# Reordering the opening of a fused block kernel: x tiles between the first weights, eight half products open at once

## The diff under test

The loads of x tiles 4 to 7 come between the first weight pieces rather than behind eight of them. The tiles are normed in pairs: the even one on VectorE, the odd one on ScalarE (before: tiles 0 to 3 on VectorE, 4 to 7 on ScalarE), all eight ahead of the end of the first half product. The first half products of all eight tiles are opened and advanced as the weight sums come, then the second halves in the same way; each open product keeps its PSUM bank, and a bank is given to the entry that finds it longest unused among those not held. The bias is added in column halves (xh). Of the weight sums, 0, 1 and 5 are GpSimd's (before: 4 and 5). All transposes of chunks 0 and 1 are copied out by ScalarE. The loads of tiles 8 to 11 and the stores of the tiles 0 to 7 sit later in the list of chunk 0, and the broadcasts of two bias rows come last before q.

```diff
@@ -96,6 +96,7 @@
 ON_POOL = (17, 19, 21, 23)
+SUM_ON_POOL = (0, 1, 5)
 def ffn_order(l, i):
@@ -117,8 +118,8 @@
 def a_order():
-    o = [("ld", n) for n in range(4)] + [("bl", 0)] + [("wl", j) for j in range(8)]
-    o += [("ld", n) for n in range(4, 8)] + [("wl", j) for j in range(8, 14)]
+    o = [("ld", n) for n in range(4)] + [("bl", 0), ("wl", 0), ("wl", 1), ("ld", 4), ("ld", 5), ("wl", 2), ("wl", 3)]
+    o += [("ld", 6), ("ld", 7)] + [("wl", j) for j in range(4, 14)]
     cast = list(range(16, 40))
     def one_cast():
@@ -130,56 +131,79 @@
         o.extend([("ws", j)] + [("wl", k) for k in range(40) if WPREV[k] == 2 * j or WPREV[k] == 2 * j + 1])
-    o += [("br", 0), ("bb", 0, 0), ("bb", 0, 1), ("st", 0), ("rt", 0, 0), ("bc0", 0)]
-    for n in range(4):
-        if n < 3:
-            o += [("st", n + 1), ("rt", 0, n + 1)]
-        else:
-            ws(0)
-        o += [("a", 0, n), ("xf", 0, n), ("t", 0, n)]
+    def some(tiles, h, upto):
+        o.extend(("pt", ("f", 0, n, h), upto) for n in tiles)
+
+    first, second = range(4), range(4, 8)
+
+    def pair(n):
+        for t in (n, n + 1):
+            o.extend([("st", t), ("rt", 0, t)])
+            if t == n and n:
+                o.append(("t", 0, n - 1))
+        o.extend([("a", 0, n), ("a", 0, n + 1), ("t", 0, n), ("xh", n, 0), ("xh", n + 1, 0)])
+
+    o += [("br", 0), ("bb", 0, 0), ("bb", 0, 1)]
+    pair(0)
+    o.append(("bc0", 0))
+    ws(0)
+    pair(2)
+    o += [("t", 0, 3), ("ga", 0, 0)]
+    some(first, 0, 2)
     ws(1)
-    o.append(("ga", 0, 0))
-    o += [("pt", ("f", 0, n, 0), 4) for n in range(4)]
+    for t in (4, 5):
+        o += [("st", t), ("rt", 0, t)]
+    o += [("a", 0, 4), ("a", 0, 5), ("t", 0, 4), ("xh", 4, 0), ("xh", 5, 0), ("t", 0, 5), ("gb", 0, 0)]
+    some((4, 5), 0, 2)
+    some(first, 0, 4)
+    some((4, 5), 0, 4)
+    for t in (6, 7):
+        o += [("st", t), ("rt", 0, t)]
+    o += [("a", 0, 6), ("a", 0, 7), ("t", 0, 6), ("xh", 6, 0), ("xh", 7, 0), ("t", 0, 7), ("br", 1), ("br", 2)]
     ws(2)
-    o += [("pt", ("f", 0, n, 0), 6) for n in range(4)]
-    o.append(("gb", 0, 0))
+    some(range(6), 0, 6)
+    o.append(("ga", 0, 1))
+    some((6, 7), 0, 6)
     ws(3)
-    o += [("br", 1), ("br", 2)]
-    for n in range(4):
-        o += [("st", n + 4), ("rt", 0, n + 4), ("a", 0, n + 4)]
-        if n:
-            o.append(("f", 0, n - 1, 0))
+    o.append(("gb", 0, 1))
+    o += [("pt", ("f", 0, n, 0), 8) for n in range(8)]
+    o += [("xh", n, 1) for n in range(4)]
     ws(4)
-    o.append(("xf", 0, 4))
     ws(5)
-    o += [("xf", 0, 5), ("f", 0, 3, 0), ("t", 0, 4), ("t", 0, 5), ("xf", 0, 6), ("t", 0, 6), ("xf", 0, 7), ("t", 0, 7)]
-    o += [("s1", n, 0) for n in range(4)] + [("ga", 0, 1)]
-    o += [("bb", r, h) for r in (1, 2) for h in range(2)]
-    o += [("gb", 0, 1)] + [("f", 0, n, 0) for n in range(4, 8)]
-    o += [("pt", ("f", 0, n, 1), 4) for n in range(4)]
+    o += [("f", 0, n, 0) for n in range(8)]
+    o += [("xh", n, 1) for n in range(4, 8)]
+    some(first, 1, 2)
+    some(second, 1, 2)
+    some(first, 1, 4)
+    some(second, 1, 4)
     ws(6)
-    o += [("pt", ("f", 0, n, 1), 6) for n in range(4)]
+    o += [("s1", n, 0) for n in range(4)]
+    some(first, 1, 6)
     ws(7)
+    some(first, 1, 8)
+    some(second, 1, 8)
     for n in range(4):
         o += [("f", 0, n, 1), ("s1", n, 1), ("rt", 1, n)]
-        one_cast()
         if n < 3:
             o.append(("a", 1, n))
+        if n:
             one_cast()
-    o += [("f", 0, 4, 1), ("f", 0, 5, 1), ("t", 1, 0), ("t", 1, 1), ("a", 1, 3)]
+            one_cast()
+    o += [("t", 1, 0), ("t", 1, 1), ("a", 1, 3)]
     one_cast()
-    o += [("f", 0, 6, 1), ("t", 1, 2), ("t", 1, 3), ("f", 0, 7, 1)]
+    o += [("f", 0, 4, 1), ("t", 1, 2), ("f", 0, 5, 1), ("t", 1, 3)]
     one_cast()
+    o += [("f", 0, 6, 1), ("f", 0, 7, 1)] + [("bb", r, h) for r in (1, 2) for h in range(2)]
     for i in range(NCHUNK):
         aux = {k: [] for k in range(24)}
         if i == 0:
             for t in range(4):
                 aux[t] += [("s1", 4 + t, 0), ("s1", 4 + t, 1)]
                 aux[6 + t] += [("a", 1, 4 + t), ("t", 1, 4 + t)]
-                aux[12 + t].append(("ld", 8 + t))
+                aux[20 + t].append(("ld", 8 + t))
             aux[4].append(("r", 1, 1))
             for n in range(8):
-                aux[2 + n].append(("sx", 0, n))
+                aux[10 + n].append(("sx", 0, n))
         elif i == 1:
             for t in range(4):
                 aux[4 + t].append(("st", 8 + t))
@@ -469,9 +493,11 @@
 EARLY = [0] * 8
 _uses = [0] * 8
 _banks = (5, 6, 7, 0, 1, 2, 3, 4)
-_turn = 0
-for _e in ORDER:
-    if _e[0] == "pt":
+_taken = {_b: _n - 8 for _n, _b in enumerate(_banks)}
+_held = {}
+for _n, _e in enumerate(ORDER):
+    _open = _e[0] == "pt"
+    if _open:
         _e = _e[1]
     if _e == ("qd", 0):
         EARLY = list(_uses)
@@ -482,16 +508,21 @@
         for _q in valued(_e[1]):
             if is_first_diag(_q):
                 _e = ("bc", QUADS[_q][4])
+                _open = True
     if _e[0] in ("bb", "t", "ga", "f", "q", "k", "v", "n", "b2", "bc", "p") and not by_dma(_e) and _e not in SHARED:
-        _b = _banks[_turn % len(_banks)]
-        _turn += 1
+        _b = min((b for b in _banks if b not in _held.values()), key=lambda b: _taken[b])
+        _taken[_b] = _n
         SHARED[_e] = (_b, _uses[_b])
         _uses[_b] += 1
+    if _open:
+        _held[_e] = SHARED[_e][0]
+    else:
+        _held.pop(_e, None)
 ATTENDED = {_e for _e in ORDER[ORDER.index(("oe", NUNIT - 1)):] if _e in SHARED}
-ON_DVE = {("t", 0, 4), ("t", 0, 5)} | {("t", 1, _n) for _n in range(4)}
-
-ON_ACT = {("a", 0, _n) for _n in range(4, 8)} | {("a", 1, _n) for _n in range(3)}
+ON_DVE = {("t", 1, _n) for _n in range(4)}
+
+ON_ACT = {("a", 0, _n) for _n in range(1, 8, 2)} | {("a", 1, _n) for _n in range(3)}
 XNUSE = {}
@@ -771,9 +803,11 @@
         def summed(e, j):
-            e.wait_ge(v_ws, j + 1 - 2 * (j > 5) - (j - 3) * (3 < j < 6))
-            if j > 3:
-                e.wait_ge(g_ws, min(2, j - 3))
+            m = sum(p <= j for p in SUM_ON_POOL)
+            if j + 1 - m:
+                e.wait_ge(v_ws, j + 1 - m)
+            if m:
+                e.wait_ge(g_ws, m)
         def sum_pieces(e, j):
@@ -858,9 +892,9 @@
             const(e.memset(GE[:, :, :], 0.0))
             assert n == G_CONST
-            def add_bias(x, b):
-
-                for f in range(0, D, 256):
+            def add_bias(x, b, columns=D):
+
+                for f in range(0, columns, 256):
                     i = e.tensor_tensor(x[:, f:f + 256], x[:, f:f + 256], b[:, f:f + 256], ALU.add)
                 return i
@@ -871,9 +905,15 @@
                     read_out(e, ("bb", 0, 1))
                     e.wait_ge(v_a[l], m + 1)
                     add_bias(xtile(l, m), BF).then_inc(g_b[l], 1)
+                elif en[0] == "xh":
+                    m, h = en[1], en[2]
+                    f = slice(512 * h, 512 * h + 512)
+                    read_out(e, ("bb", 0, h))
+                    e.wait_ge(v_a[0], m + 1)
+                    add_bias(xtile(0, m)[:, f], BF[:, f], 512).then_inc(g_bh[h], 1)
                 elif en[0] == "wc" and en[1] in ON_POOL:
                     cast_piece(e, en[1], e.tensor_copy).then_inc(g_wc, 1)
-                elif en in (("ws", 4), ("ws", 5)):
+                elif en[0] == "ws" and en[1] in SUM_ON_POOL:
                     sum_pieces(e, en[1]).then_inc(g_ws, 1)
                 elif en[0] == "xb":
                     m = en[1]
@@ -1125,6 +1165,8 @@
                     i, t = divmod(n, 4)
                 if kind == "v" and n == 0 and h == 0 and not begin:
                     cast(e, 39)
+                if kind == "f" and en[1] == 0 and 4 <= n < 8 and h == 0 and not begin:
+                    transposed(e, ("t", 0, n))
                 if kind == "p" and not begin:
                     if t == 0 and h == 0:
                         e.wait_ge(d_ol[i % 2], 16 * (i // 2 + 1))
@@ -1148,7 +1190,7 @@
                         a = WQKV[:, w, dc, hp * 128:(hp + 1) * 128]
                         b = XT2[:, i % 2, dc, :]
                     m = e.matmul(sbank(en), a, b, start=(dc == 0), stop=(dc == DCN - 1))
-                if upto == DCN:
+                if begin < DCN == upto:
                     was_filled(m, en)
             for en in ORDER:
@@ -1241,7 +1283,7 @@
                 elif kind == "s1":
                     read_out(e, ("f", 0) + en[1:])
                     half_stats(1, en[1], en[2])
-                elif kind == "ws" and en[1] not in (4, 5):
+                elif kind == "ws" and en[1] not in SUM_ON_POOL:
                     sum_pieces(e, en[1]).then_inc(v_ws, 1)
                 elif kind == "t" and en in ON_DVE:
                     filled(e, en)
@@ -1277,7 +1319,10 @@
                     l, n, h = en[1], en[2], en[3]
                     x = xtile(2 * l, n)[:, h * 512:(h + 1) * 512]
```

(6 more changed lines are left out.)

## The computation

```python
x = x + 0.5 * ffn(layernorm(x))       # same weights as in the last line
x = x + attn(layernorm(x))            # 16 heads of 64, causal, biases bq, bk, bv, bp
x = x + 0.5 * ffn(layernorm(x))
# ffn: scores = softmax(xf @ W_gate) over 7 gates; top 2, normed to sum 1
#      experts go by position and share W_expert, capacity holds all tokens
#      out = xf @ W_shared.T + sum_of_top2 * (xf @ W_expert.T) + bias
```

## Baseline

| what | before |
|---|---|
| time, median of 3 runs | 1199.82 us (1197.13 to 1200.55) |
| the profiled execution's own time | 1197.53 us |
| its span, slowest core (all cores) | 1196.0 us (1184.5 to 1196.0) |
| TensorE busy with matmuls | 1117.4 us (93%) |
| VectorE / ScalarE / GpSimd busy | 877.2 / 734.4 / 596.5 us |
| chain that ended last | TensorE 70%, VectorE 12%, issue 7%, DMA 4%, ScalarE 3% |
| TensorE busy in the first 180 us | 146.21 us |

### Its profile

The page is one execution under the profiler, slowest core; times in us unless marked ns, Lnnn a source line. Parts: engine busy times, 40 slices in busy tenths (PEclk is TensorE's granted clock), DMA queues, the critical chain, the costliest instruction groups (busy, mean ns, idle before and its releaser), DMA issues.

```text
span 1196.0 us, 30204 instructions; the slowest of 8 cores (1184.5 to 1196.0 us)
## 1 busy us (share of the span) xinstructions
PE 1117.4 (93%) x9102; PEld 435.0 (36%) x9102; DVE 877.2 (73%) x1462; ACT 734.4 (61%) x937; POOL 596.5 (50%) x789
## 2 busy tenths in 40 slices
PE   4789998998999999999989999999889999999997
PEld 2333333333333333333333333333333333333343
DVE  5675678777687678877867755658787787888865
ACT  3353144656676677677757777767667676776711
POOL 5624565257045515804540654745492764738362
PEclk9799999998999999999999999999999999999999
DMA  9989668795365548537543754645574766856142
GB/s 283 326 262 305 173 143 189 214 245 138 99 168 174 136 142 219 136 106 164 172 112 125 167 155 139 196 132 203 135 214 121 220 165 203 178 171 215 37 154 89
DMA packets 206771, 207.03 MB, mean 173 GB/s; under 512 B 127251, under 2 KB 171795, under 8 KB 206614
## 3 DMA queue, kind: packets, MB, share of 16 engines
q1 hardware_dynamic: 198560, 200.85, 60.1%
q10 hardware_dynamic: 8054, 4.25, 1.3%
HBM read 117.23 MB, written 66.85 MB: 154 GB/s over the span
## 4 chain that ended last, share of the span: by engine, by line
PE 70%; DVE 12%; issue 7%; DMA 4%; ACT 3%; SPq 2%; POOL 1%; DVEq 1%; ACTq 0%; POOLq 0%
PE PS L1150 44%; PE PS L1049 10%; PE PS L1072 10%; PE PS L1098 3%; DVE BNS L1226 2%; DVE XN L1254 2%; PE PS L1091 2%; DMA ATT<-wte 1%; DVE PSB L1346 1%; DVE QKS L1296 1%; SPq L981 1%; DMA XT<-XN 1%; DVE XC L1281 1%; DMA XC<-x 1%; DMA qd<-QKS 1%
## 5 line engine op out<-in xcount | busy, mean ns | idle before, releaser
L1462 ACT ACTIVATE PT<-PS,MB 128x1024 bf16<-128x1024 f32 (+3 forms) x428 | 406.9, 991 | 174.4 <-PE PS L1049 169.7
L894 POOL TENSOR_TENSOR SQ<-QKS 128x256 bf16<-128x256 bf16 x256 | 185.5, 746 | 226.5 <-DVE QKS L1296 194.8
L1462 ACT ACTIVATE ATT<-PS,MB 128x1024 bf16<-128x1024 f32 x212 | 196.9, 968 | 96.3 <-PE PS L1049 96.3
L1150 PE MATMUL PS<-XT,WQKV 128*128 128x512 bf16 x1024 | 244.6, 383 | 3.6 <-ACT WQKV L804 2.0
L1150 PE MATMUL PS<-WF,XT 128*128 128x512 bf16 x1024 | 247.3, 387 | 0.1
L908 POOL TENSOR_TENSOR OTT<-OS,RR 128x256 bf16<-128x256 f32 x124 | 96.4, 798 | 211.2 <-ACT RR L1473 199.9
L864 POOL TENSOR_TENSOR XC<-XC,BF 128x256 f32<-128x256 f32 x192 | 153.2, 828 | 90.9 <-DVE XN L1254 90.9
L1049 PE MATMUL PS<-ATT 64*128 64x512 bf16 (+3 forms) x1280 | 185.3, 352 | 12.3 <-ACT PT L1462 7.9
L1150 PEld LDWEIGHTS PS<-WF,XT 128*128 128x128 bf16 x1024 | 92.7, 99 | 130.2 <-issue 37.9
L1150 PEld LDWEIGHTS PS<-XT,WQKV 128*128 128x128 bf16 x1024 | 91.0, 98 | 133.7 <-issue 40.8
L1150 PE MATMUL PS<-WQKV,XT 128*128 128x512 bf16 x512 | 124.8, 381 | 6.0 <-DVE VST L1307 4.8
(11 more groups left out here) (105 smaller groups left out, 1212.5 us busy)
## 6 DMA issues: line engine op xcount, KB each, us to landing
XC<-x SPq DMA_DIRECT2D x30, 512.0 KB, 7.0
x1d<-XC SPq DMA_DIRECT2D x30, 512.0 KB, 5.5
XC<-x1d SPq DMA_DIRECT2D x18, 512.0 KB, 6.0
out<-XC SPq DMA_DIRECT2D x18, 512.0 KB, 3.8
ATT<-qd SPq DMA_DIRECT2D x64, 128.0 KB, 3.0
ATT<-kd SPq DMA_DIRECT2D x16, 512.0 KB, 4.9
ATT<-vd SPq DMA_DIRECT2D x16, 512.0 KB, 5.7
od<-OTT SPq DMA_DIRECT2D x62, 128.0 KB, 3.0
```

The source lines that it names most:

```text
L894: i = e.tensor_tensor(SQ[:, m % 8, f], q[:, f], q[:, f], ALU.mult)
L1150: m = e.matmul(sbank(en), a, b, start=(dc == 0), stop=(dc == DCN - 1))
L1462: e.activation(ptile(k)[:, 2 * m:2 * m + 2, off:512], PS[:, S_BANK + 2 * m:S_BANK + 2 * m + 2, off:512], AF.Exp, bias=MB[:, u // HPN, hp % ...
```

## Timing with the edit

New time over old: 1.0035, so close to no change.

The changed kernel takes 1203.15 us (median of 9 runs), the kernel before 1198.55 us (median of 9 runs); the ratio is 1.0035 with a 95% interval of 1.0023 to 1.0048. It is slower by 0.35%, where 1188 us was predicted.

What follows compares the result with a forecast made beforehand. The prediction took the opening to be bound by the weights' landing, with later stages bound by TensorE. q 10 to 15 us earlier and 1 to 2 us off ahead of k summed to about 12 us: 1188 us, range 1181 to 1198.

Steps and rivals of the forecast that it cites:

- The hole in the FFN products goes: Opening: TensorE, nearly still from 32 to 44.7 us while tiles 4 to 7 are normed, would lose that gap.
- q at 60 to 65 us: End of the opening: the first q product would begin at 60 to 65 us, 10 to 15 us earlier.
- the term of 15 us: After loads land at about 42 us: last step, evictions, second norm and four transposes may take 15 us more.
- k still waits for a ScalarE cast, 1 to 2 us off: Ahead of k: the wait for a ScalarE cast, 2.00 us before, stays, with 1 to 2 us taken off.
- Landing of Wq, Wk and Wv over full queues: Opening: DMA at 330 to 337 GB/s remains the limit; Wq cast at about 60 us, Wk and Wv behind it.
- Later stages keep the shift: After the opening: later stages are bound by TensorE and keep the earlier start, about 12 us in sum.
- The way to slower: Opening: first sums, 2.35 us each on GpSimd, delay products at low clock; q about 78 us, 1203 us; slower 0.07.

## Review

### Why the prediction was wrong

Two steps failed. The forecast gain of about 12 us hung on q beginning 10 to 15 us earlier; it began 2.4 us earlier on the mean, because half of the FFN matmuls were still to be done when the prediction thought the FFN nearly over. And the wait ahead of k, for which 1 to 2 us were taken off, became longer instead, together with the one ahead of v; that made the kernel slower and not merely no faster.

The main cause of the measured outcome, slower than before, is one weight cast. The new order has eight of the 24 casts ahead of the first q product, the old one nine, and behind that ScalarE does one cast per product, each after the store of that product. So the last Wk cast moved behind the last q store and the last Wv cast behind the last k store. TensorE's waits there rose from 2.02 to 2.84 us and from 0.95 to 2.67 us (means of the eight cores). With the ninth cast put back alone, the changed kernel took 1198.63 us, a ratio to before of 0.9987 (0.9974 to 1.0000); with one cast taken away alone, the old kernel took 1204.68 us, 1.0043 (1.0027 to 1.0059), where the whole change took 1203.15 us, 1.0035. The cast accounts for the loss against before, not for the missing gain: with it put back the kernel is still over 10 us above the 1188 us that were predicted.

The Trainium skill, page "TensorE: Matmul & The Clock Gate", section "Architectural detail: the array is 16× 32×32, not 1× 128×128", says that ScalarE's queue is strictly first in, first out. The trace agrees: the cast that k waited for started at 90.38 us, behind the last q store at 89.96.

Point by point:

- **The hole in the FFN products goes: right.** Between 30 and 50 us TensorE was busy for 17.8 us at a granted clock of 1.00, where before it had 13.6 us at 0.73 and 0.59. On the slowest core the products ended at 60.6 us; before, they ran until q began at 75.1. But the hole was smaller than the prediction had it, which saw TensorE nearly still from 32 to 44.7 us: in that stretch it was busy for 6.4 of 12.8 us, with transposes, gate products and broadcasts that the new order still has to do.
- **q at 60 to 65 us: wrong, the term of 15 us was half of what it is.** The mean of the cores went only from 74.9 to 72.5. The prediction let the FFN weights land at 42 us and gave 15 us to the last step, the evictions, the second norm and the transposes. On the slowest core q came at 73.3, so this took 31 us. What the term left out is TensorE's own work: at that time all 64 matmuls of the second halves were still to come. The eight open products hold all eight PSUM banks; the first halves ended at 43.6 us, the second halves began at 45.3, after a wait of 1.75 us for VectorE to evict a first half, and ran without a break for 15.3 us. The prediction itself put all 128 matmuls at about 31 us, which from their start at 22 us gives 53 us and not 42, but did not use that bound. VectorE took the first second-half product at 56.1 us; the last of the four transposes was done at 69.6, and the bias broadcasts and the evictions that they wait for took the rest: 12.7 us from the last FFN product to q. So evictions, norm and transposes alone were near the 15 us. Landing was not the bound here: the last two weight sums, at 49.5 and 53.0 us, stood behind VectorE's own work and waited for no DMA. This account is read from the rows; no run took the second halves out of the way. Before, this norm chain ran while TensorE still had products of tiles 4 to 7; now all products end together and nothing runs beside it.
- **What was won at q's start was lost inside q.** In the 14 us around the second norm, 60 to 74 us, TensorE of the slowest core was busy for 6.8 us, at a mean granted clock of 0.71; from 73.4 to 76.0 us, in the first q products, it was 0.50. The q products took 15.8 us on the mean instead of 14.0. So 2.4 us won less 1.9 us lost, then 0.8 us more ahead of k and 1.7 us more ahead of v, make the v products 2.0 us later (108.9 instead of 106.9).
- **"k still waits for a ScalarE cast, 1 to 2 us off": wrong, and this step made the kernel slower.** The right wait was named, but it grew by 0.8 us; the casts ahead of q were not counted in the diff, and the wait ahead of v, which grew by 1.7 us, was not looked at. A wait that the profile before shows already at 2.00 us meant that the sixteenth cast, the last of Wk, was on the path, so that a cast moved from ahead of q to behind it was likely to show.
- **Landing of Wq, Wk and Wv over full queues: not the bound.** The last Wq cast waited for DMA until 57.2 us where Wq was cast as it came, close to the 60 us of the prediction, but with twelve casts ahead of q TensorE waited for no cast of Wk or Wv at all. With Wq's casts taken out of the second norm (nine ahead of q in all), q began 2.0 us earlier on the mean than with nine casts at their places.
- **Later stages keep the shift: only in part.** With twelve casts ahead of q, v began 2.6 us earlier than before the change; five of eight cores then waited up to 4.15 us for the first attention loads, 1.0 us was left when the first scores began, and the time was 1198.38 us, no faster than before beyond the interval (0.9976 to 1.0007).
- **The way to slower (first sums late on GpSimd, q at about 78 us, 1203 us): not what happened.** The products began at 19.2 us on the slowest core, 2.8 us earlier than on that of before, and q began earlier too. That its 1203 us is the measured time is luck.

What stays open: the two waits explain 2.5 us of the mean, and the time of the slowest core rose by 4.6 us. Slow matmuls behind a wait add 1.4 to 3.0 us on a core where they occur (1.7 us in the first v products of the slowest core), but the profiles show one execution of each kernel, so how often they set the slowest core was not measured.

### What to carry to other kernels

When an order list is rewritten, count for each engine how many of its entries stand ahead of each gate (a point at which another engine waits for it), before and after; a helper that is paced by the stage behind it (one cast per product) can turn one missing entry into a later gate at every stage that it feeds, as it did here ahead of k and of v. Moving work forward gains only what the next serial chain lets through: look at what runs beside that chain once its cover is gone. An engine that idles while its operands land (here ScalarE from 38 to 58 us) is a place for such casts: put there, they let q begin 2.0 us earlier, at 1196.81 us in all, though a gain in time over the nine casts (1198.63 us) is not clear of the noise.

### What the runs showed of the hardware

A wait on TensorE could cost more than its length, but the length alone did not decide it. In the old kernel with eight casts ahead of q, behind waits of 3.27 to 3.42 us ahead of k, the first 16 matmuls took 4.99 to 6.57 us on all eight cores instead of 3.61. With the broadcasts of two bias rows moved behind the first q products, behind waits of 2.66 us, they took 5.30 us on four of eight cores; before the change, behind about 2.0 us, on two of eight. Yet in the changed kernel four cores waited 2.99 us ahead of k, and all four then took 3.61 us.

The first eight q matmuls with the broadcasts moved took 3.57 us on the slowest core, 0.45 each, at a granted clock of 0.50; 48 k matmuls in a row took 10.53 us, 0.22 each, and from 97.5 to 107.0 us, while they ran on that core, the granted clock was 1.00: these are the two levels, 1.2 and 2.4 GHz. The Trainium skill, page "TensorE: Matmul & The Clock Gate", section "Wait — 56ns, not 53.3ns?", gives 426.7 and 215.7 ns from start to start for a matmul of 512 columns at the two levels. The traces come within 5% of both.
